# Layer 1 of a four-layer graph network: adjacency polynomial with a stored square, and its normalising on other engines

**Trace summary.** One profiled execution on the slowest core, in us unless ns is written; L12 is line 12 of the kernel. 1 busy time (PEld: TensorE's weight loads), 2 busy tenths in 40 slices (PEclk: granted clock), 3 DMA queues, 4 the chain that ended last, 5 costly groups with the idle time before them and its releaser, 6 DMA issues.

```text
span 416.9 us, 9004 instructions
## 1 busy us (share of the span) xinstructions
PE 390.3 (94%) x2906; PEld 356.2 (85%) x2906; DVE 338.6 (81%) x1193; ACT 211.3 (51%) x497; POOL 202.1 (48%) x274
## 2 busy tenths in 40 slices
PE   7788999999999999999999999999999999999877
PEld 6668888898979899898989897989989898887756
DVE  2985778979797988979797979888797978778883
ACT  3726254655656555546455565555464655423221
POOL 4623242565463647383655636373737464433132
PEclk9879999999999999999999999999999999999998
DMA  6232200000000000000000000000000000000001
GB/s 170 76 95 84 88 16 1 2 0 26 0 25 0 25 0 0 25 0 25 0 25 0 25 0 25 0 15 10 0 25 0 25 2 25 2 25 2 1 27 51
DMA packets 19551, 9.83 MB, mean 24 GB/s; under 512 B 1744, under 2 KB 19408, under 8 KB 19536
## 3 DMA queue, kind: packets, MB, share of 16 engines
q1 hardware_dynamic: 18832, 9.18, 7.6%
q10 hardware_dynamic: 704, 0.46, 0.5%
HBM read 5.44 MB, written 4.19 MB: 23 GB/s over the span
## 4 chain that ended last, share of the span: by engine, by line
PE 68%; DVE 16%; issue 6%; ACT 5%; SPq 1%; DMA 1%; DVEq 1%; POOL 1%
PE wide L970 33%; PE bank2b L970 10%; PE bank0b L970 10%; DVE xn L609 9%; PE bank0a L970 5%; PE bank2a L970 4%; PE wide L978 2%; ACT z_hi L398 2%; PE bank0b L978 2%; PE bank0a L978 2%; DMA x_all<-in_x_dram 1%; DVE stats L593 1%; POOL rstd L269 1%; DVE x_all L744 1%; ACT p L465 1%
## 5 line engine op out<-in xcount | busy, mean ns | idle before, releaser
L265 POOL TENSOR_TENSOR var_eps<-meanvar,eps_t 128x4 f32<-128x4 f32 x64 | 14.0, 219 | 136.3 <-DVE meanvar L600 136.3
L609 DVE TENSOR_SCALAR xn<-x_all,meanvar,rstd 128x128 f32 (+1 forms) x192 | 69.9, 428 | 1.4 <-POOL rstd L269 1.3
L269 POOL TENSOR_TENSOR rstd<-var_eps,minus_half 128x4 f32<-128x4 f32 x64 | 65.4, 1022 | 3.8
L307 POOL TENSOR_TENSOR pT<-exp_s,adjT 128x512 f32<-128x512 f32 x32 | 40.8, 1276 | 49.8 <-ACT exp_s L443 49.8
L593 DVE BATCH_NORM_STATS2 stats<-x_all 128x6 f32 (+1 forms) x256 | 55.3, 278 | 6.0 <-DMA x_all<-in_x_dram 4.2
L970 PE MATMUL wide<-z_hi,adjT_hi 128*128 128x256 f32 x192 | 58.1, 302 | 0.7 <-DVE z_lo L809 0.6
L970 PE MATMUL wide<-z_hi,adjT_lo 128*128 128x256 f32 x192 | 54.3, 283 | 0.0
L970 PE MATMUL wide<-z_lo,adjT_hi 128*128 128x256 f32 x192 | 54.2, 282 | 0.0
L398 ACT ACTIVATE z_hi<-wide 128x512 fp32r<-128x512 f32 (+1 forms) x51 | 29.2, 572 | 31.6 <-PE wide L970 31.6
L970 PE MATMUL wide<-w_hop_hi,hT_hi 128*128 128x256 f32 x128 | 42.6, 333 | 2.6 <-DVE hT_lo L823 1.6
L809 DVE TENSOR_TENSOR z_lo<-wide,z_hi 128x512 fp32r<-128x512 f32 (+1 forms) x51 | 32.9, 647 | 10.1 <-ACT z_hi L398 10.1
(11 more groups left out here) (195 smaller groups left out, 1112.8 us busy)
## 6 DMA issues: line engine op xcount, KB each, us to landing
x_all<-in_x_dram SPq DMA_DIRECT2D x32, 128.0 KB, 2.2
out_dram<-x_all SPq DMA_DIRECT2D x32, 128.0 KB, 1.8
w_raw<-in_L_gnn_weight_dram SPq DMA_DIRECT2D x1, 448.0 KB, 5.8
adj_nat<-in_adj_dram ACTq DMA_DIRECT2D x1, 256.0 KB, 6.3
w<-in_L_gnn_W_dram SPq DMA_DIRECT2D x2, 64.0 KB, 4.6
q_nat<-in_L_gnn_q_dram ACTq DMA_DIRECT2D x1, 64.0 KB, 2.3
k_nat<-in_L_gnn_k_dram ACTq DMA_DIRECT2D x1, 64.0 KB, 2.5
v_sb<-in_L_gnn_v_dram ACTq DMA_DIRECT2D x1, 64.0 KB, 6.3
```

The lines of the kernel that those rows point to most:

```text
L265: nc.gpsimd.tensor_tensor(var_eps[n][:], meanvar[n][:, :, 1], eps_t[:], ALU.add).then_inc(var_eps_ok[n], 1)
L269: nc.gpsimd.tensor_tensor(rstd[n][:], var_eps[n][:], minus_half[:], ALU.pow).then_inc(rstd_ok[n], 1)
L307: nc.gpsimd.tensor_tensor(pT[:, b], exp_s[:, b], adjT[:], ALU.mult).then_inc(pT_ok[b], 1)
L609: last = nc.vector.tensor_scalar(xn[n][:, t, :], x_all[:, g, t, :], meanvar[n][:, t, 0:1], rstd[n][:, t:t + 1], ALU.subtract, ALU.mult)
```

**Timings so far.**

| | before |
|---|---|
| median of 3 runs | 418.53 us |
| span of the profiled execution | 416.9 us |
| TensorE (PE) busy | 390.3 us, 94% |
| VectorE (DVE) busy | 338.6 us, 81% |
| ScalarE (ACT) busy | 211.3 us, 51% |
| GpSimd (POOL) busy | 202.1 us, 48% |
| DVE normalising, three layers (L609), 192 times | 69.9 us, mean 428 ns |
| POOL inverse deviation, the power (L269), 64 times | 65.4 us, mean 1022 ns |
| chain that ended last | PE 68%, DVE 16%, issue 6%, ACT 5% |

**Task.**

```
h = relu(layernorm(x))
y = h W0 + A h (W1 + W4) + A A h (W2 + W5) + A A A h (W3 + W6)
x = x + y
```

**Modification.** Layer 1 becomes U = A h, V = h (weights 0 and 1) + U (weights 2 and 3) in two column blocks V0 and V1, and y = V0 + A A V1, with A A computed once in the set-up and split into high and low. `propagate` forms U, transposed, from h in its natural layout; `direct` and `hopped` are the two halves of V; `second_hop` is the product with A A. Four dozen products a group are left. Layer 1's normalising goes from VectorE to ScalarE, with the ReLU in it, and h in natural layout is split there and on GpSimd (`nat_high`, `nat_low`). The order of the bodies changes: layer 3's last addition comes one pass later, and `moments(3)` and `moments(0)` stand before `normalise(3)`. The core of the diff:

```diff
-            def body(s, layer3=True, next_group=True):
+            def nat_low(g):
+
+                pool.wait_ge(nat_hi_ok, g + 1)
+                nc.gpsimd.tensor_tensor(nat2[1][:], xn[1][:], nat2[0][:].bitcast(fp32),
+                                        ALU.subtract).then_inc(nat_ok, 1)
+
+            def body(s, layer3=True, out3=True, next_group=True):
+                nat_low(s - 1)
+                inv_std(2, s - 2)
+                if out3:
+                    add_diagonal(s - 4)
+                if layer3:
+                    inv_std(3, s - 3)
                 masked(0, s)
-                masked(1, s)
                 if next_group:
                     inv_std(0, s + 1)
+                masked(1, s)
+                pair_low(s - 2)
                 inv_std(1, s)
-                if layer3:
-                    pair_low(s - 2)
-                    add_diagonal(s - 3)
-                inv_std(2, s - 1)
-                inv_std(3, s - 2)
+                pair_low_rest(s - 2)
 
 
...
+            def normalise_1(g):
+
+                act.wait_ge(s_x, 32)
+                act.wait_ge(shift_ok[1], g + 1)
+                for t in range(TG):
+                    last = nc.scalar.activation(xn[1][:, t, :], x_all[:, g, t, :], ACT.Relu,
+                                                bias=shift[1][:, t:t + 1], scale=rstd[1][:, t:t + 1])
+                last.then_inc(xn_ok[1], 1)
+
+            def nat_high(g):
+
+                act.wait_ge(xn_ok[1], g + 1)
+                copy(nat2[0][:], xn[1][:]).then_inc(nat_hi_ok, 1)
 
 
             act.wait_ge(setup["qk_t"], 1)
...
+            def u_high(g):
+
+                act.wait_ge(u_done, g + 1)
+                copy(u2[0][:], u_place).then_inc(u_hi_ok, 1)
+
...
+            def body(s, project=True, layer3=True, next_group=True):
+                if project:
                     copy_g(s)
-                high_part(2, s - 1)
-                if layer3:
+                u_high(s - 1)
+                if project:
                     copy_hv(s)
                 scores(0, s)
...
                     h0_scaled(s - 3)
                 pair_low_high(s - 2)
+                normalise_1(s)
+                nat_high(s)
                 if next_group:
...
+
+            def u_low(g):
+                dve.wait_ge(u_hi_ok, g + 1)
+                nc.vector.tensor_tensor(u2[1][:], u_place, u2[0][:].bitcast(fp32), ALU.subtract).then_inc(u_ok, 1)
+
+            def v_low(g, halved=False):
+                low_part(v2, v_place, v_hi_ok, v_ok, g, halved)
 
             def h1_low(g):
                 dve.wait_ge(h0_diag_ok, g + 1)
...
@@ -860,39 +905,30 @@
                     dve.wait_ge(out3_done, g + 1 + more)
                     add_to_x(3, g, wide[1 if halved else 3][:, its, 0, :], its)
 
-            def body(s, layer3=True, next_group=True):
+            def body(s, layer3=True, out3=True, next_group=True):
+                relu_low(1, s - 1)
+                u_low(s - 1)
+                normalise(2, s - 2)
+                if layer3:
+                    moments(3, s - 3, x_ok[2], s - 2)
+                if out3:
+                    layer3_out(s - 4)
+                if next_group:
+                    moments(0, s + 1, s_x, s * 32 + 64)
                 if layer3:
                     normalise(3, s - 3)
-                z_low(1, s - 1)
-                if next_group:
-                    moments(0, s + 1, s_x, s * 32 + 64)
+                v_low(s - 1)
                 pair_scores(s - 2)
                 if layer3:
                     relu_low(3, s - 3)
                 attention_out(s)
                 pair_sums(s - 2)
                 moments(1, s, x_ok[0], s + 1)
-                z_low(0, s - 1)
+                layer1_out(s - 1)
                 if layer3:
                     h1_low(s - 3)
-                else:
-                    pair_low_full(s - 2)
-                normalise(1, s)
-                if not layer3:
-                    pair_low_rest(s - 2)
-                layer1_out(s - 1)
-                relu_low(1, s)
                 moments(2, s - 1, x_ok[1], s)
                 layer2_out(s - 2)
-                if next_group:
-                    moments(3, s - 2, x_ok[2], s - 1)
-                z_low(2, s, halved=not next_group)
-                normalise(2, s - 1)
-                if not next_group:
-                    z_low(1, s, halved=True)
-                    moments(3, s - 2, x_ok[2], s - 1)
-                if layer3:
-                    layer3_out(s - 3)
 
 
...
+            def square():
 
                 for jt in range(T):
-                    last = mm_split(z_place(hop)[:, it, :], [a[:, jt, it * P:(it + 1) * P] for a in adjT2],
-                                    [p[:, jt * GB:(jt + 1) * GB, :] for p in z2[hop]], False, jt == T - 1)
+                    for kt in range(T):
+                        last = mm(v_place[:, jt, :], adj_nat[:, kt, jt * P:(jt + 1) * P], adjT[:, kt, :],
+                                  start=kt == 0, stop=kt == T - 1)
+                last.then_inc(setup["sq_t"], 1)
+
+            def propagate(g):
+
+                pe.wait_ge(nat_ok, g + 1)
+                bank_read(x_ok[1], g)
+                for b in range(GB):
+                    for jt in range(T):
+                        last = mm_split(u_place[:, b, :], [h[:, jt * GB + b, :] for h in nat2],
+                                        [a[:, jt, :] for a in adjT2], b == 0 and jt == 0, jt == T - 1)
+                last.then_inc(u_done, 1)
+
+            def products(it, src2, c, start):
+
+                for b in range(GB):
+                    o = wide[1][:, it].rearrange("p c (b d) -> p b c d", b=GB)[:, b]
+                    last = mm_split(o, [h[:, b, it, :] for h in src2], [w[:, c:c + 2, :] for w in w_hop2],
+                                    start and b == 0, False)
                 return last
+
+            def direct(g, it):
+
+                if it == 0:
+                    pe.wait_ge(hT_low_ok[1], g + 1)
+                else:
+                    pe.wait_ge(u_ok, g + 1)
+                products(it, [h[:].rearrange("p (i b) n -> p b i n", b=GB) for h in hT2[1]], 0, True)
+
+            def hopped(g, halved=False):
+
+                pe.wait_ge(u_ok, g + 1)
+                for its, _ in parts(halved):
+                    for it in range(T)[its]:
+                        last = products(it, [h[:].rearrange("p b (i n) -> p b i n", i=T) for h in u2], 2, False)
+                    last.then_inc(v_done, 1)
+
+            def second_hop(g, halved=False):
+
+                pe.wait_ge(v_ok, g + T if halved else g + 1)
+                for its, _ in parts(halved):
+                    for it in range(T)[its]:
+                        for jt in range(T):
+                            last = mm_split(y_place[:, it, :], [a[:, jt, it * P:(it + 1) * P] for a in sqT2],
+                                            [p[:, jt * GB:(jt + 1) * GB, :] for p in v2], False, jt == T - 1)
+                    last.then_inc(y_done, 1)
 
             def scores(b, g):
 
...
-            def body(s, layer3=True, next_group=True):
-                if layer3:
+            def body(s, project=True, layer3=True, next_group=True):
+                if project:
                     project_g(s)
-                horner_32(s - 1)
-                if layer3:
+                propagate(s - 1)
+                if project:
                     project_v(s)
+                direct(s - 1, 0)
                 scores_0(s)
-                horner_2(s - 1)
+                direct(s - 1, 1)
+                hopped(s - 1)
                 transposes(2, s - 2)
                 scores_1(s)
                 if layer3:
                     transposes_3(s - 3)
                 pair_products(s - 2, tanh_ok[0], s + 1)
                 attend(s)
-                horner_1(s - 1)
+                second_hop(s - 1)
                 if layer3:
                     learnt_h(s - 3)
                 pair_self(s - 2)
@@ -1201,11 +1252,10 @@
                 if next_group:
                     pe.wait_ge(x_ok[0], s + 1)
                     transposes(0, s + 1)
-                horner_0(s - 1)
-                transposes(1, s)
                 if layer3:
                     learnt_out(s - 3)
                 pair_lower(s - 2)
+                transposes(1, s)
 
 
```

More of the change, by code:

```diff
@@ L40, in four_layer_gnn @@
     NE = e_vals.shape[1]
-    assert NE == P and NG > LAYERS
+    assert NE == P and NG > LAYERS + 1 and HOPS == 3
     ctx = ExitStack()
@@ L68, in four_layer_gnn @@
         minus_half, minus_one, eps_t = (sb(n, [P, TG]) for n in ("minus_half", "minus_one", "eps_t"))
-        minus_mean = sb("minus_mean", [P, TG])
-        shift = sb("shift", [P, TG])
+        minus_mean = {n: sb(f"minus_mean{n}", [P, TG]) for n in (0, 1)}
+        shift = {n: sb(f"shift{n}", [P, TG]) for n in (0, 1)}
         ident = sb("ident", [P, P])
@@ L89, in four_layer_gnn @@
         adjT2 = halves("adjT", [P, T, N])
```

(162 more changed lines are left out.)

75 lines of the change are left out of this document (31 added, 44 removed).

**Outcome.** Change in run time: +12.0%.

The changed kernel took 468.73 us (median of 4 runs, 468.34 to 470.22), against 419.25 us before on the same chip: 1.1196 times, 95% interval 1.1157 to 1.1235. The profiled execution spans 467.0 us, 50.1 us more than before.

A forecast was written before the change was run, and what follows sets the result against it. It took the repeating part as bound by TensorE, with one stretch where VectorE decides. A pass of 24.1 us, 1.4 longer, gave +19 over about 14 passes, less 6 at the ends: 431 us, range 404 to 442.

The forecast's parts named there:

- the longer path: From the end of attention over moments, inverse deviation, ScalarE's normalising and h's split to the first dozen: 9.8 us.
- the path and not TensorE's work would set the pass: Per pass: 9.8 us before the first dozen, where TensorE's own work is 8.2; pass 24.1 us, 1.4 longer.
- the first part: End of attention to layer 1's first dozen: 9.8 us, ending with GpSimd's low part of h and some 0.5 of handovers.
- TensorE's part of the pass stays the same when it starts later: From the layer 3 transposes to the end of attention: 5.2 us, kept as before in the new pass.
- The sum: The new pass added up: 9.8 + 1.4 + 7.7 + 5.2 = 24.1 us.
- both sets of moments cost 1.35 us each: On VectorE ahead of the layer 3 transposes: two sets add 2.7 us to 5.05, making 7.7 us.
- the first and last groups would give back 6 us: Pipeline ends: a shorter chain of hops, with no other work to cover it, gives back an estimated 6 us.
- TensorE's 23 us: Five dozens of layer 1's products become four: 16 x 1.43 = 23 us would go if TensorE alone decided.
- the forecast's case in which TensorE alone decides: VectorE reaches normalise 3 in time, moments fitting its idle time; passes 21.3 us, about 396 us; chance of faster 0.25.

**Why the prediction had the side right and the size wrong.**

The measured change is +50 us (468.73, for 418.53 and 419.25 before); foreseen was 431 us, 12 us slower, with 442 as the upper end. The main cause is one item of VectorE's order: the moments of layer 3 were moved from the end of a pass to a place shortly ahead of layer 3's normalising. With only them put back in the changed kernel it took 423.05 us, 45.7 us less, or 1.0095 times the kernel before. And VectorE's new order alone, with both sets of moments moved in the old kernel and nothing of layer 1 changed, took 478 us or more. Putting back only the other set that was moved, the moments of layer 0, was not run; by an estimate from the trace it would leave some 1.5 us of a wait of 1.95.

The forecast missed by 37.7 us. The passes account for 20.1 of it by a fall of TensorE's clock, the first and last groups for about 16.4, and the longer path, which was foreseen, for the rest.

- **That the path and not TensorE's work would set the pass: right.** A dozen products fewer would have made a pass of 21.3 us; the trace shows 24.53 us where the clock stayed up, for 22.74 before, and 24.1 was foreseen. The parts were close too: from the end of attention over moments, inverse deviation and ScalarE's normalising to the first dozen 10.2 us (9.8 foreseen), from there to the layer 3 transposes 9.4 (9.1 foreseen), and from those to the end of attention 4.9 (5.2). In the 11 passes between 97.72 and 387.60 us this makes 11 x 1.79 = 19.7 us. That the first part fits so well is partly luck: its end was to be the split of h on GpSimd, which was done 0.3 us before the dozen started; in its place ScalarE's copy of layer 0's transposes (TensorE waited 0.5 us for it) and layer 0's products (1.1 us) came last.
- **That TensorE's part of the pass stays the same when it starts later: wrong, the step that failed.** The sum kept 5.2 us from the layer 3 transposes to the end of attention. The late transposes leave TensorE idle for 1.95 us in each pass, and in 8 of those 11 passes its granted clock then fell to 0.51, the lower level, for about 7 us. From the transposes to the end of attention took 8.15 us in such a pass, and the pass 27.04: 8 x 2.51 = 20.1 us more, as much as the path itself. With eight useless products put into the wait, the clock stayed at 1.00, all passes took 24.6 us, and the kernel 451.29. So the idling lets the clock fall; why the other 3 passes, with the same idling, kept it is open. The sum had durations at the upper level only and no term for the clock; the one sign in the profile before was that its wait there, 0.56 us, was short. The Trainium skill, "TensorE: Matmul & The Clock Gate", section "HAM oscillation — how this bites in real kernels", says that a wait that comes back in every turn of a loop can throttle TensorE each time, so that the next part starts at half the clock; this trace agrees in 8 of the 11 passes, as with 0.51 from 290 to 297 us behind idling from 287 to 289, and not in the other 3.
- **That both sets of moments cost 1.35 us each: right in the sum, wrong in the split.** With the moments of layer 3 back alone, the whole wait of 1.95 us went. With the moments of layer 0 alone moved ahead in the old kernel, a pass grew by 0.3 us only and the kernel to 422.57, as layer 3's normalising fell from 2.10 to 1.11 us once it no longer ran beside GpSimd's mask.
- **That the first and last groups would give back 6 us: wrong.** The 11 passes account for 39.7 of the 50.1 us, and the other 10.4 lie around them: 2.7 ahead and 7.7 behind. Right behind the 11 passes the layer 3 transposes wait once more, 2.9 us, and the clock is at 0.59 from 395 to 400 us. From the last addition of layer 1 to the end took 40.9 us, for 38.1; there the late products of layer 3 wait 2.8 us for VectorE. With the moments of layer 3 back alone this wait stays, and the ends are still 4.6 us longer than before. The wait was not tried by itself.
- **Where TensorE's 23 us went.** With the order mended the kernel is still 0.9% slower than before, not 5% faster: passes of 22.5 to 22.6 us, for the 21.3 of the forecast's case in which TensorE alone decides, and longer ends. Taking away the wait for the split of h and putting ScalarE's copy of layer 0's transposes ahead gave 22.25 us and 418.62, no difference from before: 11 passes were 5.5 us shorter than in the old kernel, and what lies around them 4.9 us longer. GpSimd's list was then the one that set the pass. So within a pass the dozen that was saved is covered by paths that lie within a few tenths of each other, and no single one was shown to hold all of it; what the passes did gain went in the ends.

**What to carry to other kernels.**

When work is moved between in-order lists, look for what was moved in front of the item that the bound engine waits for, and price that wait first. An item put there can cost far more than its own length, as 1.3 us of moments a pass here cost 45.7 us over the kernel, or hardly anything, as the other set cost 0.3 us a pass in the old kernel. A wait on TensorE that recurs in every pass is not priced by its own length alone: add what the products behind it cost at the lower clock, and put that case into the range. Price the first and last groups of a pipeline from rows of their own; here they were off by 16 us. Check with the narrowest undoing, one item of one list, before blaming the new arithmetic.

**What the runs showed of the hardware that was not expected.**

- A TensorE that stood still for 1.9 to 2.0 us went to the lower clock in 8 of 11 passes and kept the upper one in the other 3, with the same wait; in the lower state eight products of 128 columns took 1.9 us for 1.0. In the kernels whose passes held waits of 0.5 to 0.9 us only, the clock stayed at 1.00 in nearly every stretch of the passes (0.99 once, by a fall behind a wait of 2.5 us in one of the first passes).
- VectorE's normalising of four tiles takes 1.1 us with little or nothing large on GpSimd beside it and 1.7 to 2.1 beside a GpSimd operation of 1.27 us on 128x512, while the statistics of the moments take 0.86 in both cases. The Trainium skill, "SBUF — State Buffer", section "SBUF: two separate sides", says that VectorE, in some of its modes, and GpSimd share a pair of ports that one of them holds for a whole instruction. The trace agrees for the normalising (2.10 beside the mask, 1.11 with most of it clear of the mask), and shows no such loss for the moments; no run here shows the ports themselves.
